# Two attention layers and two expert layers on one core: routing steps, row transfers, a unit's transposes and nine exponentials placed elsewhere

**Trace summary.** How to read it: one execution, slowest core, us unless ns; L and a number is a source line. 1 busy time by engine, 2 the same in 40 slices (tenths; PEclk the granted TensorE clock), 3 DMA queues, 4 the chain that set the end, 5 groups by cost and what they waited for, 6 DMA issues and landing times.

```text
span 1112.1 us, 20128 instructions
## 1 busy us (share of the span) xinstructions
PE 951.1 (86%) x7039; PEld 389.1 (35%) x7039; DVE 655.4 (59%) x1773; ACT 822.6 (74%) x1028; POOL 260.2 (23%) x366
## 2 busy tenths in 40 slices
PE   3989989999719999567999999999999999539993
PEld 1222212222219999231222222222222222238982
DVE  7252522410145555376999778877887788335554
ACT  2879989999704444166999999999999999214441
POOL 1432224123234555000000003000300040045552
PEclk9989989999959999888999999999999999759997
DMA  7969711461311111369000000000000031111114
GB/s 199 233 190 264 213 67 60 149 195 51 92 49 41 48 49 49 88 181 217 9 8 9 9 8 28 9 9 1 20 1 2 1 96 38 39 34 47 49 48 132
DMA packets 77211, 84.33 MB, mean 76 GB/s; under 512 B 7584, under 2 KB 65289, under 8 KB 77065
## 3 DMA queue, kind: packets, MB, share of 16 engines
q1 hardware_dynamic: 65240, 59.03, 19.3%
q0 software_dynamic: 10848, 23.23, 7.0%
q10 hardware_dynamic: 1040, 0.98, 0.3%
HBM read 38.72 MB, written 44.30 MB: 75 GB/s over the span
## 4 chain that ended last, share of the span: by engine, by line
PE 63%; ACT 13%; DVE 12%; issue 5%; DMA 4%; POOL 2%; SPq 1%; ACTq 0%; POOLq 0%; DVEq 0%
PE ps L1395 24%; PE ps L1363 17%; ACT ring L762 12%; PE ps L1498 4%; PE ps L1507 4%; PE ps L1499 3%; PE ps L1500 3%; POOL slot_rows L626 2%; PE ps L1403 2%; DVE zgT L1169 1%; DVE zgT L1171 1%; DMA score_rows<-ring 1%; PE ps L1277 1%; PE ps L1488 1%; PE ps L1424 1%
## 5 line engine op out<-in xcount | busy, mean ns | idle before, releaser
L762 ACT ACTIVATE ring<-ps 128x1024 f32<-128x1024 f32 (+3 forms) x832 | 701.2, 1052 | 39.3 <-PE ps L1363 31.6
L1395 PE MATMUL ps<-ring,vs 128*32 128x512 f32 (+3 forms) x3328 | 437.5, 588 | 0.2 <-POOL ring L542 0.2
L1363 PE MATMUL ps<-qa,ka 51*128 51x512 bf16 (+4 forms) x1664 | 288.3, 378 | 35.1 <-ACT ring L762 16.5
L1363 PEld LDWEIGHTS ps<-qa,ka 51*128 51x128 bf16 (+1 forms) x1664 | 72.8, 93 | 435.1 <-ACT ring L762 407.6
L775 ACT ACTIVATE ring<-ps 128x256 f32<-128x256 f32 (+1 forms) x114 | 52.0, 456 | 136.7 <-PE ps L1500 132.7
L1395 PEld LDWEIGHTS ps<-ring,vs 128*32 128x32 f32 x3328 | 70.4, 109 | 118.0 <-issue 101.4
L1498 PE MATMUL ps<-zgT,w_lower 128*128 128x256 f32 x304 | 91.0, 299 | 7.8 <-DVE zgT L1171 7.7
L542 POOL TENSOR_SCALAR_AFFINE_SELECT ring<-ring 128x256 f32<-128x256 f32 x128 | 51.5, 409 | 188.8 <-ACT ring L762 187.4
L1193 DVE TENSOR_TENSOR ring<-ring,ps 128x256 f32<-128x256 f32 (+1 forms) x114 | 57.5, 507 | 58.2 <-ACT ring L775 56.4
L936 DVE COPY out_room<-ps 128x512 f32<-128x512 f32 x32 | 22.0, 688 | 115.7 <-PE ps L1395 115.7
L1499 PE MATMUL ps<-zgT,upper 128*128 128x256 f32 x304 | 87.1, 287 | 0.0
(11 more groups left out here) (173 smaller groups left out, 821.5 us busy)
## 6 DMA issues: line engine op xcount, KB each, us to landing
slot_rows<-pad_rows SPq DMA_DIRECT2D x6, 2730.0 KB, 21.1
upper<-upper_weights POOLq DMA_DIRECT2D x16, 512.0 KB, 4.8
qa<-score_rows SPq DMA_DIRECT2D x62, 96.0 KB
ka<-score_rows SPq DMA_DIRECT2D x16, 288.0 KB, 5.4
upper_weights<-temps SPq DMA_DIRECT2D x16, 256.0 KB, 2.0
ring<-choice_rows SPq DMA_DIRECT2D x16, 256.0 KB, 4.9
score_rows<-zT SPq DMA_DIRECT2D x7, 384.0 KB, 2.9
score_rows<-ring SPq DMA_DIRECT2D x6, 384.0 KB, 4.7
```

The source lines that it names most:

```text
L762: act.activation(probs[pr][:, st % depth, 0:heads, 0:w], ps[:, 2 * slot:2 * slot + heads, 0:w], ACT.Exp, scale=SCALE).then_inc(s["ex"], 1)
L1363: ins = pe.matmul(ps[:, 2 * slot + jj, 0:w], ka[rows, i, pr, P * t:P * (t + 1)], qa[rows, q % Q_RING, pr, BLK - w:BLK], start=True, stop=True)
L1395: ins = pe.matmul(ps[32 * h:32 * (h + 1), 6 + q % 2, BLK - w:BLK], vs[:, t, c0:c0 + 32], probs[pr][:, st % (RING0, RING1)[pr], j, 0:w], st ...
```

**Old kernel.**

| what | value |
|---|---|
| median of three runs | 1113.91 us |
| the profiled execution, its time | 1113.9 us |
| its span in the trace | 1112.1 us |
| busy, share of the span | TensorE 86%, ScalarE 74%, VectorE 59%, GpSimd 23% |
| causal attention, 250 to 300 us: busy TensorE, ScalarE, VectorE | 47.22, 49.31, 2.37 us |
| causal attention, 60 to 160 us: busy TensorE, ScalarE | 89.52, 86.35 us |
| full attention, 800 to 940 us: busy TensorE, ScalarE, VectorE | 136.81, 138.44 (163 calls), 116.86 us |
| expert unit, 340 to 370 us: busy TensorE | 29.05 us of 30 |
| TensorE waited at the first gate matmul (L1498) for VectorE's `zgT` (L1171), whole span | 7.7 us in 36 waits, longest 1.1 us |

**Task.**

```python
x = L0_attn_a_x                                   # 1 x 2048 x 128, float32
x = x + attn_a(_layernorm(x))                     # q = k = v = heads(x), causal softmax
x = x + ffn(_layernorm(x), router_w, w_gate, w_up, w_down)
x = x + attn_b(_layernorm(x), w_qkv, w_proj, b_proj)    # full softmax
x = x + ffn(_layernorm(x), router_w, w_gate, w_up, w_down)

def ffn(x, ...):
    scores = softmax(x @ router_w.T)              # 8 experts
    topk_scores, topk_ids = top_k(scores, 2)
    cw = one_hot(topk_ids) weighted by topk_scores / their sum
    for each expert: acc += cw[:, e] * ((silu(x @ wg) * (x @ wu)) @ wd)
```

**Modification.** In the causal layer one head's exponential moves from ScalarE to VectorE in nine steps of the last block (three segments, t in 1, 4, 7), and the second pair's value products there run up to three steps later. The router chain leaves `copy_logits` and stands at steps `TOP_AT` (24 becomes 32 for the first block of the causal layer, 57 stays 57, 104 becomes 106; the full layer's stay). Two `SECOND_AT`/`WEIGHTS_AT` numbers of the first block grow by 2 and 3. GpSimd scatters a block's rows of both choices behind one segment (8, 9, 13) where it did one choice behind each of two segments. The key loads for head groups 1 to 3 and the queries 1 to 7 of the full layer are issued behind all first-group loads. In a unit the transposes of the next unit stand ahead of the first part of the down product.

```diff
+TOP_AT = ((32, 57, 106), (78, 142, 206))
-SECOND_AT = ((34, 66, 114), (90, 154, 218))
-WEIGHTS_AT = ((36, 68, 117), (92, 156, 220))
+SECOND_AT = ((36, 66, 114), (90, 154, 218))
+WEIGHTS_AT = ((39, 70, 117), (92, 156, 220))
@@ vector_steps
+        if n == 0 and b == NBLK - 1 and i > 0 and t in (1, 4, 7):
+            chosen.append(st)
+def shared_no(n, st):
+    return SHARED[n].index(st) + n * len(SHARED[0])
@@ late
-    return min(LATE[n], (left + 1) // 2)
+    since = st - FIRST[0][len(SEGS) - GROUPS]
+    return min(LATE[n] if n else max(0, min(LATE[1], since // 2)), (left + 1) // 2)
@@ attention_loads, full layer
                         load_keys(1, g, 0)
-                        if g < 2:
-                            load_queries(1, GROUPS * g)
+                        if g == 0:
+                            load_queries(1, 0)
+                    for g in range(NBLK):
                         load_keys(1, g, 1)
-                        if g < 2:
-                            for i in range(1, GROUPS):
-                                load_queries(1, GROUPS * g + i)
+                    for q in range(1, Q_RING):
+                        load_queries(1, q)
@@ gpsimd, causal layer
-                if 8 <= q < 8 + 2 * (NBLK - 2):
-                    dispatch(0, (q - 8) // 2, q % 2)
+                if q in (8, 9, 13):
+                    dispatch(0, (8, 9, 13).index(q))
                 if q in (13, 14):
-                    dispatch(0, 2, (q - 13))
                     load_upper(0, q - 13)
@@ exp_pass
+                    if n == 0 and m + k == 0:
+                        for half in range(2):
+                            dve.wait_ge(s_stored[half], 16 * EXPERTS)
@@ copy_logits: router(n, b) goes; attention_vector:
+                        if p == TOP_AT[n][b]:
+                            router(n, b)
@@ after attention_vector(0), and likewise (1)
+            router(0, NBLK - 1)
@@ ffn_products
                         pe.wait_ge(s["y"], u + 1)
+                        turn_tokens(u + 1)
                         down(u, e, 0)
-                        turn_tokens(u + 1)
```

More of the change, by code:

```diff
@@ L107 @@
 SHARED = [vector_steps(n) for n in range(2)]
+def shared_no(n, st):
+    return SHARED[n].index(st) + n * len(SHARED[0])
 def late(n, st):
     left = len(STEPS[n]) - 1 - st
-    return min(LATE[n], (left + 1) // 2)
+    since = st - FIRST[0][len(SEGS) - GROUPS]
+    return min(LATE[n] if n else max(0, min(LATE[1], since // 2)), (left + 1) // 2)
 def late_at(n, p):
-    return [st for st in range(max(0, p - LATE[n]), min(p + 1, len(STEPS[n]))) if st + late(n, st) == p]
+    return [st for st in range(max(0, p - LATE[1]), min(p + 1, len(STEPS[n]))) if st + late(n, st) == p]
 def seg_done(n, q):
@@ L977, in copy_logits @@
                                     ps[:, 7, 0:TPB * EXPERTS].rearrange("p (t e) -> p t e", e=EXPERTS)).then_inc(s["lc"], 1)
-                    router(n, b)
                 def exp_pass(st, k):
-                    m = SHARED[n].index(st)
+                    m = shared_no(n, st)
                     a, y, f, v = (temps[:, u, :] for u in ((0, 1, 2, 3), (2, 1, 0, 3))[m % 2])
                     chain_ = (PASSES - 2) * m
+                    if n == 0 and m + k == 0:
+                        for half in range(2):
+                            dve.wait_ge(s_stored[half], 16 * EXPERTS)
                     if k == 0:
@@ L1253, in _ @@
             attention_vector(1)
+            router(1, NBLK - 1)
             slots(1, NBLK - 1)
@@ L1350, in scores @@
                         if idx % 2 == 0 and (idx - SLOTS) // 2 in SHARED[n]:
-                            pe.wait_ge(s["cl"], SHARED[n].index((idx - SLOTS) // 2) + 1)
+                            pe.wait_ge(s["cl"], shared_no(n, (idx - SLOTS) // 2) + 1)
                     elif n == 0 and idx == 0:
@@ L1390, in values @@
                         if pr == 1 and st in SHARED[n]:
-                            pe.wait_ge(s["dx"], SHARED[n].index(st) + 1)
+                            pe.wait_ge(s["dx"], shared_no(n, st) + 1)
                     for j in range(2):
```

**Forecast.** It took ScalarE to bound the causal attention, TensorE the expert units, and both the full attention. Causal stalls 5, exponentials 3.5 and expert units 5 summed to 13.5 us, hence 1100.4 us, range 1094 to 1108 us.

**Effect.** The kernel now needs 2.9% less time.

The changed kernel takes 1081.20 us (median of four runs, 1079.48 to 1082.07) against 1113.83 us: a ratio of 0.9705, 95% interval 0.9688 to 0.9722.

The account below looks back on a forecast made before the run.

Parts of the forecast that it names:

- The expert units: In the expert layers, transposes ahead of the down product let VectorE prepare next tokens while TensorE multiplies; counted 5 us.
- takes most of the 7.7 us of waits: In the expert units, moved transposes remove most of TensorE's 7.7 us of waits for the next tokens; counted 5 us.
- The gather: In expert units, if it moves up too little, TensorE loses 0.5 us in each of 38 units: 1124 us; slower 0.04.
- the chain counted at 4.9 us: In an expert unit, gather issue to landing about 3.65 us plus transposes to issue 1.25 us, together 4.9 us.
- a unit of about 5.3 us: In the expert layers, the assumed unit length of about 5.3 us, into which the 4.9 us to the gather's landing fits.
- The loads: In the full layer, the reordered loads were given nothing, as they meet no wait on ScalarE.
- meet no wait on ScalarE: In the full layer, the claim that no ScalarE wait hangs on the reordered loads, so they gain nothing.
- The stall at the token weights: In the causal layer, VectorE's 13.5 us stand for GpSimd's scatter goes once both choices are scattered behind segment 8: about 4 us.
- The router: In the causal layer, moving it off step 24, where layernorm work stands, may take 1 us more of ScalarE's waits.
- The exponentials: In the causal layer, nine one-head exponentials, each shorter on ScalarE by 433 ns, are worth 3.9 us; counted 3.5 us.
- The price of 433 ns a call: In the causal layer, a one-head exponential is shorter on ScalarE by 1167 - 734 = 433 ns.
- the full layer shows TensorE keeping up: For the causal layer's exponentials: TensorE keeps up with a ScalarE so relieved, as in the full layer; supports the 3.5 us.

**Why the prediction was wrong.**

It forecast faster, which held, and 1100.4 us (1094 to 1108); the kernel took 1081.2 us. It counted 13.5 us where 32.6 were won. The main cause of the measured gain is waiting taken out: two stops of TensorE in each expert unit (14.3 us: with the transposes alone put back behind the down product the kernel took 1095.55 us), two stalls of the causal layer (about 5 us each by the two traces), and a write of rows held up in SyncE's queue (6 us by the times: with the loads of the full layer alone put back in their old order it took 1087.14 us).

**The expert units, counted 5 us, measured 14.3.** The step that failed is "takes most of the 7.7 us of waits": it took the row of one wait for all that there was to win. Before, a unit took 5.53 us; with TensorE never waiting it takes 4.91. Of these 0.62 us the forecast saw the 0.21 us for which the first gate matmul waited for VectorE's copy of the transposed tokens (`zgT`, 7.7 us in 36 waits). Not seen were, first, the wait of the down product for VectorE's product of the hidden values (`h`), which stood in the weight loads' row of the page before and hardly in the matmuls' (0.2 us):

```profile
L1507 PEld LDWEIGHTS ps<-wd,ring 128*128 128x128 f32 x608 | 73.7, 191 | 7.8 <-DVE ring L1193 7.7
```

A kernel with the transposes in the middle of the down product's first part, in which only this stop remained, ran units of 5.10 us, so it is worth 0.19 us. Second, the stop for `zgT` itself is 0.43 us: matmuls start every 0.12 us but are drawn 0.28 us long, so the first 0.16 us of a stop lies under the last one's modelled tail (0.21 and 0.16 make 0.37 of the 0.43). By the best units 38 of them would have won 23.6 us. What the traces show in the way of most of the other 9 is the loop of a unit's stores, their landing and VectorE's next write of `y`, 5.0 us long with next to no wait in it before (0.3 us, now 49.3 us); no run took it away.

**The gather (GpSimd's fetch of the next unit's rows), feared as the way to lose 19 us.** The argument that it moves up with the transposes was right: in the first units it landed before them. But the chain counted at 4.9 us was held against "a unit of about 5.3 us", which took 5.53 before and 4.91 after, so nothing was left over: the transposes' weight loads waited for it 15 times, 4.9 us in all. And its place in GpSimd's queue, behind the two stores of the unit before, was not in the argument; through it a late store reaches TensorE. The row chosen for the fear, a fields copy that waited 0.51 us for it, was the only one of its kind in that layer.

**The loads, counted nothing, measured 6 to 8 us.** The step that failed is "meet no wait on ScalarE". Waits had been read from 520 us on, and ScalarE's one wait for the row writes, 7.2 us, ends at 512.69. SyncE issued these writes behind 14 query loads (6.4 us of issue) and a wait of 2.4 us for earlier query rows to land, both read with the old order put back. With the key loads alone back among the writes nothing was lost (1078.89 us), so it was the query loads with their wait, and not the traffic of the key loads. Issue and wait were not tried apart.

**The stall at the token weights, counted 4 us, measured up to 5.4.** The chain of causes was right: with the scatter's old places VectorE stood 12.2 us again. The size was short: the count stopped at ScalarE's wait of 3.8 us, but behind it TensorE's clock was granted at 0.50 for some microseconds, and ScalarE waited a second time, 1.38 us. The time with the old places, 1082.55 us, is not clearly different from 1081.2, so its worth in the median is not settled.

**The router, counted 1 us, measured about 5.** The step that failed is the size. ScalarE's wait of 3.52 us at 73.6 us was in the same total as the other stall's, and was not looked up by time. Behind it stood VectorE's router, copy-out, layernorm and division in a row, and TensorE waited 3.0 us for the last of them, now 0.5. It, too, was followed by half clock, until 77 us. This rests on the two traces alone; no run put the router back by itself.

**The exponentials, counted 3.5 us, measured 0.5 or less.** Without the nine the kernel took 1080.79 us. The price of 433 ns a call was near the truth (calls of 1024 elements start 904 ns apart, and behind one of 512 the next starts after 478 ns), though by luck: it was taken from drawn durations that overlap. The step that failed is "the full layer shows TensorE keeping up". The three segments took 27.02, 26.47 and 27.12 us for 27.25 each, 1.1 us of 3.8, and 0.8 us of the 1.1 went at the layer's end. ScalarE waited 2.5 us for scores in that stretch, 0.8 us without the nine. The full layer does not show it either: 512 calls 904 ns apart, 69 of them shorter by 426 ns, would take 433 us there, an estimate from the same starts, and they took 448.4 (462.8 with no short call), so there too about half was lost. TensorE was at 25.4 us of 27 before and is at 26, and 1.7 us it waited for VectorE's first pass on the scores. Which of the two, its own work or this wait, holds the steps is argued from these rows, not shown by a run.

**What to carry to other kernels.**

Before a wait's worth is counted, list all stops of the bounding engine by time over the whole stretch, its weight loads' rows too, and add what the modelled tail of a matmul hides and what the clock loses after a stop. When a queue holds both stores that free buffers and loads that are wanted later, add up what the loads take to issue (here 6.4 us for 14) and the waits that they bring into the queue (2.4 us); the traffic of four larger loads in the same place cost the kernel nothing. A loop that nobody waits for sets the pace once the one above it is shortened: work out its length (here store, landing, next write: 5.0 us against 5.53) before promising the full gain. A call's cost is read from the distance of two starts, not from its drawn duration.

**What the runs showed of the hardware.**

A stop of TensorE of about 3 us (69 to 72 us) was followed by some 5 us at a granted clock of 0.50, in the first 4 of which ScalarE was busy for 0.89 us: the two waits of 3.52 and 1.49 us there, 5.0 us together, hold the stop and its aftermath. Stores of 128 rows by an indirect DMA usually landed in time for a 5.0 us loop, but now and then 1.5 us later (VectorE waited 2.91 us at 362.18 where 1.27 us is usual); what delayed those was not found. Row writes of 384 KB took 3.0 us from issue to landing in the changed kernel and 5.7 us with key loads between them.
